# Moving the second layer's modulation, the mask making and the order of a drain in a two-layer kernel

**Trace summary.** One profiled execution on the slowest core, in us unless ns is written; L12 is line 12 of the kernel. 1 busy time (PEld: TensorE's weight loads), 2 busy tenths in 40 slices (PEclk: granted clock), 3 DMA queues, 4 the chain that ended last, 5 costly groups with the idle time before them and its releaser, 6 DMA issues. The chain is left out here.

```text
span 2741.5 us, 46871 instructions
## 1 busy us (share of the span) xinstructions
PE 2287.2 (83%) x14317; PEld 1241.4 (45%) x14317; DVE 1678.2 (61%) x3668; ACT 1329.9 (49%) x2942; POOL 209.2 (8%) x373
## 2 busy tenths in 40 slices
PE   4669999897999848999999999999752688888778
PEld 2235555564666622334344433444242355555545
DVE  4788887623333338888788878888178244453323
ACT  2345555433333221666666656666612355555535
POOL 0111110000000010000000000000000000006300
PEclk7879999998999965999999999999976899999889
DMA  3000000010011122111110111100100000001000
GB/s 116 15 16 24 16 8 8 8 46 16 5 42 47 46 68 62 27 37 28 33 37 19 34 26 37 37 2 2 32 11 0 31 9 9 8 9 32 16 31 9
DMA packets 82303, 72.77 MB, mean 27 GB/s; under 512 B 21542, under 2 KB 79455, under 8 KB 82054
## 3 DMA queue, kind: packets, MB, share of 16 engines
q1 hardware_dynamic: 75142, 65.80, 8.0%
q0 software_dynamic: 3648, 2.15, 0.4%
q10 hardware_dynamic: 3264, 1.77, 0.2%
HBM read 50.05 MB, written 25.79 MB: 28 GB/s over the span
## 5 line engine op out<-in xcount | busy, mean ns | idle before, releaser
L1377 DVE TENSOR_REDUCE att_mx<-att_MX 128x1 f32<-128x512 f32 (+3 forms) x1280 | 704.4, 604 | 141.8 <-DVEq L1375 113.3
L1364 ACT ACTIVATE att_Pr<-att_ST 128x512 f32<-128x512 f32 (+3 forms) x1280 | 581.0, 542 | 296.4 <-ACTq L1363 279.9
L1246 PE MATMUL att_MX<-att_K,att_Q 48*128 48x512 bf16 (+3 forms) x1280 | 346.5, 361 | 67.3 <-PEq L1245 57.1
L1270 PE MATMUL att_ST<-att_Q,att_K 51*128 51x512 bf16 (+7 forms) x2560 | 338.8, 347 | 9.7 <-PEq L1268 8.5
L1290 PE MATMUL att_OV<-att_Pr,att_Vg 128*32 128x512 f32 (+3 forms) x2560 | 302.7, 545 | 0.1
L1246 PEld LDWEIGHTS att_MX<-att_K,att_Q 48*128 48x128 bf16 x1280 | 99.8, 94 | 379.1 <-issue 359.7
L1270 PEld LDWEIGHTS att_ST<-att_Q,att_K 51*128 51x128 bf16 (+1 forms) x2560 | 139.6, 94 | 92.7 <-issue 46.8
L506 PE MATMUL mix_pF<-mix_xm,cmw_Wfk 128*128 128x512 f32 x256 | 121.2, 626 | 19.8 <-DVE mix_xm L741 10.2
L919 PE MATMUL fq_pF<-fq_fT,fq_w1T 128*128 128x512 f32 x256 | 112.4, 593 | 3.1 <-issue 1.6
L524 PE MATMUL mix_pO<-cmw_Wfv,mix_kf 128*128 128x256 f32 x512 | 112.1, 380 | 2.5 <-ACT mix_sg L577 2.5
L932 PE MATMUL fq_pO<-fq_w2T,fq_g 128*128 128x256 f32 x512 | 112.4, 380 | 0.0
(11 more groups left out here) (326 smaller groups left out, 3502.4 us busy)
## 6 DMA issues: line engine op xcount, KB each, us to landing
qk_pieces<-fq_piece SPq DMA_DIRECT2D x48, 256.0 KB, 3.0
att_Q<-qk_pieces SPq DMA_DIRECT2D x384, 32.0 KB, 1.8
att_K<-qk_pieces SPq DMA_DIRECT2D x336, 32.0 KB, 1.8
mix_xin<-in_x SPq DMA_DIRECT2D x8, 512.0 KB
mix_xres<-in_x SPq DMA_DIRECT2D x8, 512.0 KB, 3.8
out<-x SPq DMA_DIRECT2D x8, 512.0 KB, 2.9
mod_wmod<-in_L_wmod SPq DMA_DIRECT2D x2, 1536.0 KB
hT<-in_w SPq DMA_DIRECT2D x2, 1024.0 KB, 7.4
```

The costliest lines, as they stand in the source:

```text
L1246: mm = pe.matmul(MX[:, (u[0] + half) % 3, 0:cols], Q[k, 0, mxg[1], c, p, rr * P:(rr + 1) * P], K[k, 0, mxg[1], w, p, 0:cols], start=True, ...
L1270: mm = pe.matmul(ST[:, 2 * p + half, r0:], K[k, part, eg[1], n // CT, p, n % CT * P:(n % CT + 1) * P], Q[k, part, eg[1], c, p, r0:], start ...
L1364: act.activation(Pr[:, e % 2, 2 * half + p, r0:], ST[:, 2 * p + half, r0:], ACT.Exp).then_inc(p_ready, 1)
L1377: return dve.tensor_reduce(mx[:, c % 2, half, p, rr, w:w + 1], MX[:, (u[0] - 1) % 3, 0:cols], AX.X, ALU.max)
```

**Timings so far.**

| what | value |
|---|---|
| time, median of 3 runs | 2744.07 us (2743.86 to 2744.15) |
| time of the profiled execution | 2743.18 us |
| span in the profile | 2741.5 us |
| busy: TensorE / VectorE / ScalarE | 2287.2 / 1678.2 / 1329.9 us |
| mean granted clock of TensorE | 0.919 |
| second layer's row matmuls in modulation | 10.55 us, from 22.81 |
| last phase barrier before mix, fq, attention (first work after it) | 39.18, 619.74, 1012.67 us |
| TensorE's first matmul in attention | 1027.55 us |

**Task.**

```
mod0 = silu(c0) @ wmod0 ;  mod1 = silu(c1) @ wmod1
gate = (2 * (gate >= 0) - 1) * max(abs(gate), 0.25)           # for each gate of both layers
x = x + gate * rwkv_mix(modulated x)                          # "mix", uses mod0
x = x + gate * (gelu(f @ binarize(w1).T + b1) @ binarize(w2).T + b2)   # "fq", mod0
q, k, v = projections of the norm of x, shifted and scaled by mod1     # "fq"
x = x + gate * (softmax(q k' / 4 + causal mask) v @ wo + bo)  # attention: "att"
... routing, light local attention and heavy attention, with the rest of mod1
```

**Patch.**

- The modulation phase keeps only the first layer. `wmod` of the second layer is loaded into free space near the end of mix, and its products are made in fq: three on TensorE before the transposes of w1, three and the columns after the first `turn_f`. VectorE makes the gates in fq's step 0.
- In the first step in which no `up` is left, `down` comes ahead of `turn_q`.
- The split into bf16 pieces runs in two halves (q, then k), each with its own wait and its own stores.
- The masks, the bf16 identity and their half-split copies are made at the start of fq.
- Attention loads Q and K main parts with a semaphore apart from the rests; the first loads put main parts first.

```diff
-        silu_c = r.sb("silu_c", [P, 2, KD, B])
-        wmod = r.sb("wmod", [P, 2, KD, 6 * D])
+        silu_c = S["silu"]
+        wmod = r.sb("wmod", [P, 1, KD, 6 * D])
         ones = r.sb("ones", [P, P])
-        rep = r.sb("rep", [P, 2 * KD * B, P])
-        gate_a = r.sb("gate_a", [P, 4, 2 * D])
-        gate_b = r.sb("gate_b", [P, 4, 2 * D])
+        rep = r.sb("rep", [P, KD * B, P])
...
-                for n in range(2 * KD * B):
-                    act.activation(rep[:, n], ones[:], ACT.Copy,
-                                   scale=silu_c[:].rearrange("p l k b -> p (l k b)")[:, n:n + 1])
+                shares = silu_c[:].rearrange("p l k b -> p (l k b)")
+                for n in range(KD * B):
+                    act.activation(rep[:, n], ones[:], ACT.Copy, scale=shares[:, n:n + 1])
                 act.drain().then_inc(rep_done, 1)
-                for l in range(2):
+                for n in range(KD * B):
+                    act.activation(S["rep1"][:, n], ones[:], ACT.Copy, scale=shares[:, KD * B + n:KD * B + n + 1])
+                for l in range(1):
...
+                        sp.dma_start(S["wmod1"], blocks(ins["L1_wmod"])).then_inc(S["mod_in"], 16)
...
+                sp.wait_ge(masks, 2)
+                sp.wait_ge(S["identb_ready"], 1)
+                for whole, split in zip((above, below, S["identb"]), S["halves"]):
+                    for half in range(2):
+                        for part in range(2):
+                            sp.dma_start(split[64 * half:64 * half + 64, part],
+                                         whole[64 * part:64 * part + 64]).then_inc(halves_in, 16)
+                sp.wait_ge(halves_in, 192)
                 for t in range(LAST):
                     if live(t - 4):
                         k = t - 4
                         i, s = chunk(k)
-                        sp.wait_ge(p3_ready, k + 1)
-                        for n in range(3):
-                            for m in range(2):
+                        for m in range(2):
+                            sp.wait_ge(p3_ready, 2 * k + m + 1)
+                            for n in range(3):
...
+                def modulation(n):
+                    b, m = n // 3, n % 3
+                    if n == 0:
+                        pe.wait_ge(S["mod_in"], 16)
+                    out = slot()
+                    for k in range(KD):
+                        mm = pe.matmul(out, rep1[:, k * B + b], wmod[:, k, 512 * m:512 * m + 512], start=(k == 0), stop=(k == KD - 1))
+                    mm.then_inc(ring_full, 1)
+
+                def columns():
+                    for m in range(2):
+                        for h in range(KD):
+                            at, z = m * D + h * P, (m * KD + h) * B
+                            for k in range(KD):
+                                mm = pe.matmul(pO[:, 0, z:z + B], wmod[:, k, at:at + P], silu[:, 1, k], start=(k == 0), stop=(k == KD - 1))
+                    mm.then_inc(cols_done, 1)
...
+                for n in range(3):
+                    modulation(n)
                 turn_weights(0)
...
+                    if live(t - 2) and not live(t - 1):
+                        down(t - 2)
                     if live(t - 3):
                         turn_q(t - 3)
                     if live(t - 1):
                         for n in range(HALF, KH):
                             up(t - 1, n)
-                    if live(t - 2):
-                        down(t - 2)
+                        if live(t - 2):
+                            down(t - 2)
...
                     if t == 0:
+                        for n in range(3, 6):
+                            modulation(n)
+                        columns()
                         turn_weights(1)
...
+                def modulated(n):
+                    b, m = n // 3, n % 3
+                    src = slot()
+                    for half in range(2):
+                        at = 512 * m + half * D
+                        plus = {"bias": one[:]} if at // D % 3 == SCALE else {}
+                        last = act.activation(rows[:, 1, b, at:at + D], src[:, half * D:half * D + D], ACT.Identity, **plus)
+                    last.then_inc(ring_free, 1)
+
+                def modulated_columns():
+                    act.wait_ge(cols_done, 1)
+                    pc = pO[:, 0, 0:8].rearrange("p (m k b) -> p m k b", m=2, k=2)
+                    act.activation(cols[:, 1, 0], pc[:, 0], ACT.Copy)
+                    act.activation(cols[:, 1, 1], pc[:, 1], ACT.Identity, bias=one[:])
+
                 def gelu(k, half):
+                    if k == 1 and half == 0:
+                        act.wait_ge(gates_ready, 1)
...
-                    act.drain().then_inc(p1_ready, 1)
+                        if m % 2:
+                            act.drain().then_inc(p1_ready, 1)
...
+                act.wait_ge(consts, 1)
+                for n in range(3):
+                    modulated(n)
                 turned_weights(0)
...
-                        act.wait_ge(r1_ready, t - 3)
-                        act.activation(piece[:, 1], full_qk[:], ACT.Copy).then_inc(p2_ready, 1)
+                        for m in range(2):
+                            act.wait_ge(r1_ready, 2 * (t - 4) + m + 1)
+                            act.activation(piece[:, 1, 2 * m:2 * m + 2], full_qk[:, 2 * m:2 * m + 2], ACT.Copy).then_inc(p2_ready, 1)
...
                     if t == 0:
+                        for n in range(3, 6):
+                            modulated(n)
+                        modulated_columns()
+                        act.drain().then_inc(rows_ready, 2)
                         turned_weights(1)
...
+                def gates():
+                    dve.wait_ge(rows_ready, 2)
+                    for tr in range(2):
+                        g_row = rows[:, 1, :, (3 * tr + GATE) * D:(3 * tr + GATE + 1) * D]
+                        sign, size = (temp[:, n * B * D:(n + 1) * B * D].rearrange("p (b n) -> p b n", b=B) for n in range(2))
+                        dve.tensor_scalar(sign, g_row, 0.0, 2.0, ALU.is_ge, ALU.mult)
+                        c.link(dve.scalar_tensor_tensor(size, g_row, -1.0, g_row, ALU.mult, ALU.max))
+                        c.link(dve.tensor_scalar(sign, sign, -1.0, None, ALU.add))
+                        c.link(dve.scalar_tensor_tensor(g_row, size, 0.25, sign, ALU.max, ALU.mult))
+                    dve.sem_inc(gates_ready, 1)
...
+                dve.memset(one[:], 1.0).then_inc(consts, 1)
                 dve.wait_ge(S["raw_in"], 32)
+                dve.tensor_copy(S["identb"][:], ident[:]).then_inc(S["identb_ready"], 1)
                 binarize(0)
...
-                        dve.wait_ge(p1_ready, t - 3)
-                        dve.tensor_tensor(full_qk[:], full_qk[:], piece[:, 0], ALU.subtract).then_inc(r1_ready, 1)
+                        for m in range(2):
+                            part = full_qk[:, 2 * m:2 * m + 2]
+                            dve.wait_ge(p1_ready, 2 * (t - 4) + m + 1)
+                            dve.tensor_tensor(part, part, piece[:, 0, 2 * m:2 * m + 2], ALU.subtract).then_inc(r1_ready, 1)
...
                         binarize(1)
+                        gates()
...
+                            half = slice(2 * m, 2 * m + 2)
+                            dve.wait_ge(p2_ready, 2 * (t - 4) + m + 1)
+                            dve.tensor_tensor(piece[:, 2, half], full_qk[:, half], piece[:, 1, half], ALU.subtract).then_inc(p3_ready, 1)
...
-        LOADS = 16 * 2 * 2 * 2 * 3
-        ones_in, halves_in = r.sem("ones_in"), r.sem("halves_in")
-
-        def load(eng, i, a, c, which=(0, 1)):
-
-            for m in which:
-                for part in range(2):
+        LOADS = 16 * 2 * 2 * 3
+        ones_in = r.sem("ones_in")
+
+        def load(eng, i, a, c, which=(0, 1), parts=(0, 1)):
+
+            for part in parts:
+                for m in which:
                     for half in range(2):
                         for n, x in enumerate(PIECES[m][part]):
                             at = 64 * half + DA * n
                             src = qk[m, x, bass.ds(i, 1), 64 * a + 32 * half:64 * a + 32 * half + 32, c * CH:(c + 1) * CH]
                             eng.dma_start((Q, K)[m][at:at + DA, part, a, c],
-                                          src.rearrange("a (h d) t -> d (a h) t", d=DA)).then_inc(in_q[a][c], 16)
+                                          src.rearrange("a (h d) t -> d (a h) t", d=DA)).then_inc((in_q, in_r)[part][a][c], 16)
...
+                if p == 0 and n % CT == 0 and c == NC - 1:
+                    pe.wait_ge(in_r[eg[1]][n // CT], LOADS)
+                    pe.sem_inc(in_r[eg[1]][n // CT], -LOADS)
...
-                for c in range(NC)[::-1]:
+                for part in range(2):
+                    load(sp, 0, 0, NC - 1, (0,), (part,))
+                for c in range(NC - 1)[::-1]:
                     load(sp, 0, 0, c, (0,))
...
```

(71 more changed lines are left out.)

**Forecast.** Phases stand behind one another with barriers, so only the last chain in each counts. Terms -12 (first phase), +3 (joined head), -10 (drain) and -9 (attention's start) sum to -28 against 2744: 2716 us, range 2707 to 2726.

**Effect.**

| | before | changed |
|---|---|---|
| median | 2743.86 us (2734.77 to 2744.15, 5 runs) | 2715.0 us (2711.43 to 2720.53, 5 runs) |
| span in the profile | 2741.5 us | 2713.3 us |

What follows compares the result with a forecast made beforehand.

Steps and rivals of the forecast that it cites:

- Shorter first phase: Modulation before its barrier: without the second layer's gates (38.3 us, first layer's done at 26.2) the barrier falls 12 us earlier.
- Head of the joined pipeline: Start of the joined phase: second layer's products partly fit TensorE's idle time; with the earlier identity cast, 3 us charged.
- Drain: End of the joined phase: earlier last `down` gains about 6 us, half splits another 4 to 5; last split 10 us earlier.
- Attention's start: After the barrier: with masks made before, TensorE waits only for 6 loads per queue and landing, some 5.5 us, 9 earlier.
- The way in which it might have ended slower: Attention's eight groups: TensorE waits some 6 us each for loads ordered by part, +48 on -28, 2764 us; slower: 0.02.

**Why the prediction was right.**

The forecast was 2716 us in a range of 2707 to 2726, and 2715.0 us was measured, ratio 0.9915 (0.9901 to 0.9929). The main cause of the gain is as forecast: the phases stand behind one another with barriers, and work left three places where the other engines stood waiting. In the two traces modulation and mix gave 13.1 us, the joined phase 11.1 and attention's start 9.4, against 4.9 us lost inside attention. Each of the three was checked by undoing it or a part of it. But the sum came out closer than its terms did: the head of the joined phase was 4 us better than forecast, and attention lost nearly 5 us that no term had. That the two cancel, and that the measured time lies 1 us from the forecast, is luck.

- **Shorter first phase, forecast 12 us.** VectorE's last gates came at 25.4 us in place of 38.3, and the joined phase began 13.1 us earlier; 0.7 us of this came from the first layer's own work, which ended sooner in this execution. With the second layer's modulation put back at the head, and all else as in the changed kernel, that phase began at 620.3 us, against 608.3 us in the three other kernels measured on the same chip, and the whole took 2725.5 us where two of those took about 2715. So on that chip the term was 12.0 us.
- **Head of the joined pipeline, forecast 3 us lost.** This term had the wrong sign: 1.3 us were gained. The step that failed was "I charge 3 us" for the products between turning the first chunk and turning w2. They filled a wait of 5.61 us for VectorE, and since TensorE was now busy its granted clock in this stretch was 1.00 in place of 0.53, so that turning w2 took 1.95 us and not 3.68. What the products themselves delayed was small: they ended 0.4 us behind VectorE's work on w2. I had named the higher clock as a possibility and not counted it. With the products back in the first phase, `up` began 24.8 us into the phase again (24.4 before, 23.1 changed).
- **Drain, forecast 10 us.** 10.8 us were gained from the end of the last full step to attention (76.0 to 65.2); 0.9 us were lost again in the full steps between head and drain. The split that I gave was wrong: 6 us for running the last `down` ahead of the transposes of the norm, and 4 to 5 for the splits into bf16 pieces in halves. With `down` back behind the transposes and the halves kept, the stretch took 74.0 us, so the order gave 8.8 us, and 2.0 are left for the halves, which no run undid alone. The wait of 8.4 us for the norm stood twice in the drain; `down` covers the first one whole but for 1.5 us, and the second stays, as I had said. Up to the start of the last transposes of the norm the order alone gave 7.2 us (44.55 to 37.36 us into the stretch). With the halves alone this part was 1.1 us longer than before (43.47 to 44.55), 0.9 of it in `down` itself (15.50 us at a granted clock of 0.90, 14.56 at 0.96 before); that the halves cause this isn't shown. Behind it the halves gave 3.1 us (32.48 to 29.42), and the order another 1.6 (29.42 to 27.84), which I had not counted: the last projection's first eight matmuls took 5.17 us at a granted clock of 0.71, against 6.75 at 0.54 with `down` put back.
- **Attention's start, forecast 9 us.** 9.4 us, as the rows gave it. With masks made early and the loads left as they were, TensorE began 7.9 us after the barrier, so the masks are 7.0 of it. The order of loads is the rest, 2.4 us beside the changed kernel (5.5) and 2.8 to 3.1 beside the three on the same chip (4.8 to 5.1).
- **What was missed: 4.9 us lost within attention.** No step of the forecast had it: everything behind attention's first matmul stood at nothing in the sum. The added waits are not the cause: with them taken out of seven of eight groups the part, from the first to the last row of maxima, took 863.2 us, where the changed kernel took 864.3 and the kernel before 859.4. Nor is the order of the loads (863.6 us with the old one), nor the place of the tiles in memory (863.4 us with the changed kernel's tiles moved down, 858.8 with those of the kernel before moved up). All five kernels that make the second layer's modulation in the joined phase have a last full group of 112.3 to 112.6 us, and all three that make it at the head 111.75 to 111.94. So it goes with the move of that work, and the traces show by what means: in every kernel VectorE's list of instructions has pauses of some 0.35 us, 128 instructions apart. The move puts 6 more VectorE instructions ahead of attention (1726 in place of 1720, counted up to the first row of maxima; the kernel before has 1703), and the pauses then stand at two places a group where TensorE waits for VectorE. There TensorE's idle time is 0.44 us in place of 0.10 and 0.45 in place of 0.10, 0.70 us in sum, of the 0.6 to 1.2 us that such a group is longer than before. This is read from eight traces that agree; no run shifted VectorE's list by itself, and why the list pauses stays open.

The way in which it might have ended slower, waits of 6 us in each of attention's groups for loads now ordered by part, did not come: the groups grew by 0.6 us on average (seven took 792.5 us before and 796.6 after), and not through loads.

**What to carry to other kernels.**

In a pipeline of phases behind barriers, look at the head and the drain of each phase for waits of the main engine, and put there independent work that another phase does on the critical path; count also that busy time there lifts the clock for what follows. In a drain, where an engine's list has no other work left, move the ready call ahead of the one that waits: this order alone gave 8.8 us, where finer splitting gave about 2. And compare the stages that you did not touch as well, since 5 of 33 us were given back in one: instructions added to an engine's list ahead of a loop moved its pauses onto a path where another engine waits.

**What the runs showed of the hardware.**

- A cast of 128x128 elements on VectorE took 3.15 us before and 0.23 us in the changed kernel. Timeline of before, then of the changed kernel:

```profile
1013.36 3.51 POOL L1475 MEMSET att_Vg<- 128x4096 f32 x1
1013.79 3.15 DVE L1524 CAST identb<-ident 128x128 bf16<-128x128 f32 x1
```

```profile
606.70 0.23 DVE L1187 CAST identb<-ident 128x128 bf16<-128x128 f32 x1
```

  Before, it ran beside GpSimd's fill of 3.51 us, and the two ended 0.07 us apart (1016.94 and 1016.87). The Trainium skill, "SBUF — State Buffer", section "SBUF: two separate sides", says that GpSimd shares a pair of ports with those operations of VectorE that use both of its port pairs, as an exclusive lock: whichever starts first has it for its whole instruction, "the other fully blocks". The trace agrees, the fill having started 0.43 us ahead of the cast; in which mode the cast ran it doesn't show. The cast was not what the masks waited for last: GpSimd made them behind the same fill, until 1017.57.
- The first 60 us of attention ran at half clock (1.2 GHz) although TensorE is shown as busy. View by stretches, kernel before:

```profile
1030.00:1060.00 30.00, 26.24 (x72) 5.56 (x67) 27.35 (x48) 0.00 (x0) 0.00 (x0) 0.50 0.31 83
1060.00:1090.00 30.00, 24.80 (x96) 7.17 (x99) 24.13 (x47) 5.41 (x9) 0.82 (x4) 0.50 0.13 34
1090.00:1100.00 10.00, 10.00 (x75) 2.81 (x69) 8.09 (x14) 6.20 (x12) 0.00 (x0) 0.93 0.23 69
```

  TensorE is shown as busy for 26.24 and 24.80 of 30 us, and the clock stayed at 0.50; in the 10 us in which it is busy without a gap it was 0.93. So a high busy share in the profile doesn't tell by itself that the clock is high.
- VectorE's list of instructions has pauses of some 0.35 us that lie 128 instructions apart in the program. In attention they come at the same instruction in each of the loop's three rounds. In two kernels with different numbers of VectorE instructions ahead of attention (1703 and 1726) they come at places that lie as far apart as these numbers, by 23. One such step takes 0.46 us in place of 0.09, in each of the three rounds and in all five kernels with this list.
- Executions of one and the same kernel lie 10 us apart (2733.3 to 2743.65 us in 13 runs of the kernel before). In the profiled ones the light attention phase, which nothing here touches, took from 475.6 us at a mean clock of 0.93 (the kernel before with the unused tile) to 486.5 us at 0.91 (the changed kernel), by the starts of its first matmul and of the heavy phase's. Effects of a few microseconds can't be read from whole times there; by stretches they can.
